# Two-layer graph network: a chunk's neighbour term moved among the next unit's pairs, its later stages spread

**Trace summary.** The page is one execution under the profiler, slowest core; times in us unless marked ns, Lnnn a source line. Parts: engine busy times, 40 slices in busy tenths (PEclk is TensorE's granted clock), DMA queues, the critical chain, the costliest instruction groups (busy, mean ns, idle before and its releaser), DMA issues.

```text
span 694.0 us, 13992 instructions
## 1 busy us (share of the span) xinstructions
PE 585.3 (84%) x4979; PEld 488.0 (70%) x4979; DVE 453.8 (65%) x1495; ACT 361.5 (52%) x630; POOL 490.8 (71%) x512
## 2 busy tenths in 40 slices
PE   1089879797879869899999999999898998889864
PEld 0069778686868747688778888887686886767754
DVE  6798788687787578865556675676555656555224
ACT  3566456383646511565656585475455555555213
POOL 9587777776462777767777777777777777777740
PEclk9999999999999979999899999999898999999975
DMA  6311131131222234222322323332232223222212
GB/s 158 96 35 39 40 69 40 39 69 39 51 50 77 41 70 99 56 62 65 79 72 63 70 70 85 70 72 68 64 68 66 65 67 67 66 63 67 57 28 69
DMA packets 41445, 44.93 MB, mean 65 GB/s; under 512 B 26374, under 2 KB 29630, under 8 KB 41370
## 3 DMA queue, kind: packets, MB, share of 16 engines
q0 software_dynamic: 15360, 23.62, 17.4%
q1 hardware_dynamic: 21677, 12.71, 7.1%
q10 hardware_dynamic: 4333, 7.62, 3.2%
HBM read 39.41 MB, written 4.51 MB: 63 GB/s over the span
## 4 chain that ended last, share of the span: by engine, by line
PE 28%; POOL 25%; issue 10%; DVE 5%; ACT 1%; DMA 1%; DVEq 1%; POOLq 0%; ACTq 0%
POOL rows L632 25%; PE psum L1471 11%; PE psum L1404 5%; PE psum L1424 4%; PE psum L1488 3%; PE psum L1445 1%; DVE shared L776 1%; PE psum L1456 1%; PE psum L1698 1%; PE psum L1628 1%; DVE shared L758 1%; DMA pulled_src<-pulled_sources 1%; DVEq L866 1%; DVE shared L854 1%; ACT pull_distance L1283 1%
## 5 line engine op out<-in xcount | busy, mean ns | idle before, releaser
L632 POOL DMA_INDIRECT rows<-feature_table,src_idx x318 | 310.3, 976 | 99.3 <-issue 95.2
L1471 PE MATMUL psum<-h_parts,shared 125*128 125x288 bf16 x1650 | 217.2, 292 | 1.3 <-DVE message L821 1.3
L1471 PEld LDWEIGHTS psum<-h_parts,shared 125*128 125x128 f16 x1650 | 164.8, 100 | 48.5 <-issue 4.4
L540 POOL DMA_INDIRECT rows<-feature_table,src_idx x130 | 128.3, 987 | 53.2 <-issue 42.6
L1268 ACT ACTIVATE message<-message 128x384 f32<-128x384 f32 x96 | 49.2, 520 | 126.2 <-DVE message L793 114.8
L1628 PE MATMUL psum<-h_parts_space,shared 125*121 125x291 bf16 x650 | 113.1, 302 | 0.0
L1180 ACT CAST shared<-psum 125x550 f16<-125x550 f32 x156 | 94.5, 626 | 31.3 <-PE psum L1615 26.3
L854 DVE TENSOR_SCALAR shared<-centred_src,constants_sb 125x384 f16<-125x384 f16 (+2 forms) x432 | 107.9, 325 | 2.9 <-PE psum L1471 2.0
L1283 ACT ACTIVATE pull_distance<-centred_src,constants_sb 125x384 f16<-125x384 f16 (+1 forms) x192 | 96.9, 575 | 23.5 <-DVE centred_src L836 20.4
L1615 PE MATMUL psum<-shared 128*128 128x275 f16 x286 | 64.4, 303 | 41.0 <-DVE shared L776 23.7
L793 DVE TENSOR_TENSOR message<-rows,psum 128x384 f32<-128x384 f32 x96 | 42.2, 481 | 79.9 <-DMA rows<-feature_table,src_idx 69.9
(11 more groups left out here) (125 smaller groups left out, 520.3 us busy)
## 6 DMA issues: line engine op xcount, KB each, us to landing
rows<-feature_table,src_idx POOLq DMA_INDIRECT x448, 2.5
edges<-edge_attr SPq DMA_DIRECT2D x104, 64.0 KB
pulled_src<-pulled_sources ACTq DMA_DIRECT2D x24, 187.5 KB
x_sb<-early_sources ACTq DMA_DIRECT2D x4, 500.0 KB
feature_table<-h SPq DMA_DIRECT2D x6, 210.0 KB
x_sb<-x SPq DMA_DIRECT2D x3, 210.0 KB
early_table<-h SPq DMA_DIRECT2D x3, 210.0 KB
out<-x_mid SPq DMA_DIRECT2D x3, 210.0 KB
```

What stands on the lines that cost most here:

```text
L540: nc.gpsimd.indirect_dma_start(out=rows[:, u % RING, j, 0:FEAT], out_offset=None, in_=tables[0], in_offset=bass.IndirectOffsetOnAxis(ap=sr ...
L632: nc.gpsimd.indirect_dma_start(out=rows[:, slot, j, 0:FEAT], out_offset=None, in_=table, in_offset=bass.IndirectOffsetOnAxis(ap=index[:, t ...
L1471: last = nc.tensor.matmul(psum[:, bank, 0:3 * FEAT], pull_onehot[set_of(group) % 2][:, b, tile * TILE:(tile + 1) * TILE], h1_parts[:, b].r ...
```

**Timings so far.**

- profiled execution: 695.79 us, span 694.0 us
- TensorE busy: 585.3 us (84%)
- VectorE busy: 453.8 us (65%)
- ScalarE busy: 361.5 us (52%)
- GpSimd busy: 490.8 us (71%)
- chain that ended last: PE 28%, POOL 25%, issue 10%, DVE 5%

**Task.**

```python
h = jnp.maximum(_layernorm(x), 0.0)
agg = segment_sum(h[src], dst)                       # layer 0
deg = where(deg == 0, 1, deg)
x = x + agg / deg[:, None] @ W.T + h @ B.T
h = jnp.maximum(_layernorm(x), 0.0)
aggr = segment_sum(relu(h[src] + edge_attr @ We + be), dst)   # layer 1
g = relu((h + aggr) @ W1 + b1) @ W2 + b2
x = x + relu((g - mean(g, 0)) * rsqrt(var(g, 0) + 1e-5) * gamma + beta)
```

**Patch.** A chunk's neighbour term goes from the end of its unit to behind the third pair of the next unit. Statistics, normalisation and the splits follow one step after another, ScalarE's parts between its copies of counts. On VectorE the one-hots are cut into places and keys, and the two additions of a step stand apart, the dense one a step later. The self terms take the steps without a neighbour term, so that the early sources of layer 1 are loaded after unit 24 instead of 20. The end of the layer has an order of its own.

```diff
+for c in range(N_CHUNKS - 1):
+    AUX_MID[CHUNK_PERIODS[c] + 1].append(("neigh", c))
+free_steps = [u for u in range(1, PERIODS) if not AUX_MID[u]]
...
-        AUX_FIRST[1 + 3 * c + part].append(use)
-for c in range(N_CHUNKS - 1):
-    AUX_LAST[CHUNK_PERIODS[c]].append(("neigh", c))
+        AUX_FIRST[free_steps[3 * c + part]].append(use)
...
-        AUX_LAST[CHUNK_PERIODS[c] + 2 + half].append(("turned1", c, half))
+        AUX_LAST[CHUNK_PERIODS[c] + 4 + half].append(("turned1", c, half))
...
 # VectorE
             def period_step(u):
-                for half in range(2):
-                    if u + 1 < PERIODS:
-                        unit_onehots(u + 1, half)
-                use_aux(AUX_FIRST[u])
-                if u > 0:
-                    reduce_unit(u - 1)
+                loaded = chunks_with_neigh_at(u - 1) + chunks_with_neigh_at(u - 2)
+                if u > 0:
+                    add_gathered(u - 1)
+                unit_places(u + 1, 0)
+                if u > 1:
+                    add_dense(u - 2)
+                if chunks_with_neigh_at(u):
+                    complete_sums()
+                for c in chunks_with_neigh_at(u - 1):
+                    statistics(x_mid, c)
+                for c in chunks_with_neigh_at(u - 2):
+                    finish_features(c, general=False)
+                unit_keys(u + 1, 0)
                 if u + 1 < PERIODS:
                     gathered_onehot(u + 1)
-                later_stages(u)
-                add_gathered(u)
+                if not loaded:
+                    unit_places(u + 1, 1)
                 if u > 0:
-                    add_dense(u - 1)
-                if u == PERIODS - 1:
-                    onehots_of(0, range(EARLY_BLOCKS, BLOCKS))
-                    reduce_unit(u)
-                    add_dense(u)
-                if u in CHUNK_PERIODS or u == PERIODS - 1:
-                    complete_sums()
-                use_aux(AUX_LAST[u])
+                    unit_combine(u - 1)
+                    use_aux(AUX_MID[u])
+                    reduce_unit(u - 1)
+                if loaded:
+                    unit_places(u + 1, 1)
+                split_chunks(u)
+                unit_keys(u + 1, 1)
+                use_aux(AUX_FIRST[u])
+
+            def last_sums():
+                last = PERIODS - 1
+                onehots_of(0, range(EARLY_BLOCKS, BLOCKS))
+                add_gathered(last)
+                add_dense(last - 1)
+                unit_combine(last)
+                for c in chunks_with_neigh_at(last):
+                    statistics(x_mid, c)
+                reduce_unit(last)
+                for c in chunks_with_neigh_at(last):
+                    finish_features(c, general=False)
+                add_dense(last)
+                complete_sums()
...
 # ScalarE
+            def stage_after_pair(u, pair):
+                if pair == 0:
+                    for i in range(3):
+                        for c in chunks_with_neigh_at(u - 3 - i):
+                            h1_round(i, c)
+                if pair == PAIRS - 2:
+                    for c in chunks_with_neigh_at(u - 1):
+                        deviations(1, c)
+                for c in chunks_with_neigh_at(u - 2):
+                    if pair == PAIRS // 2:
+                        act.wait_ge(std_inv, N_CHUNKS + c + 1)
+                    own = CHUNKS[c][DVE_BLOCKS:]
+                    of_pair = {PAIRS // 2: own[0:1], PAIRS // 2 + 1: own[1:2], PAIRS - 1: own[2:]}
+                    for b in of_pair.get(pair, ()):
+                        last = normalise_block(x_mid, b)
+                    if pair == PAIRS - 1:
+                        last.then_inc(h_act, 1)
...
                     for pair in range(PAIRS):
                         copy_counts(u, pair)
+                        stage_after_pair(u, pair)
...
-                    later_stages(u)
...
 # TensorE
                         multiply_blocks(u - 1, pair_blocks(pair))
+                    if pair == PAIRS // 2 - 1:
+                        for use in AUX_MID[u]:
+                            use_aux(use, AUX_USES)
```

More of the change, by code:

```diff
@@ L88 @@
 EARLY_CHUNKS = CHUNK_BOUNDS.index(EARLY_BLOCKS)
+AUX_MID = [[] for _ in range(PERIODS)]
 AUX_FIRST = [[] for _ in range(PERIODS)]
 AUX_LAST = [[] for _ in range(PERIODS)]
+for c in range(N_CHUNKS - 1):
+    AUX_MID[CHUNK_PERIODS[c] + 1].append(("neigh", c))
+free_steps = [u for u in range(1, PERIODS) if not AUX_MID[u]]
 for c in range(N_CHUNKS):
     for part, use in enumerate((("turned", c, 0), ("turned", c, 1), ("self", c))):
-        AUX_FIRST[1 + 3 * c + part].append(use)
-for c in range(N_CHUNKS - 1):
-    AUX_LAST[CHUNK_PERIODS[c]].append(("neigh", c))
-EARLY_TURNED = [c for c in range(N_CHUNKS) if CHUNK_PERIODS[c] + 3 < PERIODS]
+        AUX_FIRST[free_steps[3 * c + part]].append(use)
+EARLY_TURNED = [c for c in range(N_CHUNKS) if CHUNK_PERIODS[c] + 5 < PERIODS]
 for c in EARLY_TURNED:
     for half in range(2):
-        AUX_LAST[CHUNK_PERIODS[c] + 2 + half].append(("turned1", c, half))
+        AUX_LAST[CHUNK_PERIODS[c] + 4 + half].append(("turned1", c, half))
 LATE_TURNED = [(c, half) for c in range(len(EARLY_TURNED), N_CHUNKS) for half in range(2)]
-AUX_USES = [use for u in range(PERIODS) for use in AUX_FIRST[u] + AUX_LAST[u]] + [("neigh", N_CHUNKS - 1)]
+AUX_USES = [use for u in range(PERIODS) for use in AUX_MID[u] + AUX_FIRST[u] + AUX_LAST[u]] + [("neigh", N_CHUNKS - 1)]
 GENERAL_AUX_USES = [use for c in range(N_CHUNKS) for use in (("turned", c, 0), ("turned", c, 1), ("self", c))
@@ L115, in chunks_with_neigh_at @@
 def chunks_with_neigh_at(step):
-    return [c for c in range(N_CHUNKS - 1) if CHUNK_PERIODS[c] == step]
+    return [c for c in range(N_CHUNKS - 1) if CHUNK_PERIODS[c] + 1 == step]
 DVE_BLOCKS = 1
@@ L764, in make_onehot, with tiles_of, unit_places, unit_keys @@
                 return compare(made[:], numbers_ps[:, 0:WINDOW], dst_of_edge)
-            def unit_onehots(u, half):
-                first = u * PERIOD
-                tiles = slice(HALF_UNIT, UNIT) if half else slice(0, HALF_UNIT)
+            def tiles_of(half):
+                return slice(HALF_UNIT, UNIT) if half else slice(0, HALF_UNIT)
+            def unit_places(u, half):
+                if u >= PERIODS:
+                    return
                 if u > 1:
                     dve.wait_ge(counted, PAIRS * (u - 1))
+                tiles = tiles_of(half)
                 compare(lo_onehot[:, u % 2, tiles], numbers_ps[:, 0:TILE],
-                        lo[:, first + tiles.start:first + tiles.stop])
-                for j in range(tiles.start, tiles.stop):
+                        lo[:, u * PERIOD + tiles.start:u * PERIOD + tiles.stop])
+            def unit_keys(u, half):
+                if u >= PERIODS:
+                    return
+                for j in range(UNIT)[tiles_of(half)]:
                     last = nc.vector.tensor_scalar(key_onehot[:, u % 2, j], key_numbers[:],
-                                                   key[:, first + j:first + j + 1], None, ALU.is_equal)
+                                                   key[:, u * PERIOD + j:u * PERIOD + j + 1], None, ALU.is_equal)
                 last.then_inc(key_onehot_ready, 1)
@@ L886, in add_gathered, with unit_combine, reduce_unit @@
                 add_window(0, start, window_ps[0][:, 0:GATHERED_WINDOW]).then_inc(gathered_added, 1)
-            def reduce_unit(u):
+            def unit_combine(u):
                 nc.vector.tensor_scalar(combine[:], slot_columns[0:SLOTS_OF_UNIT], slot_starts[:, u:u + 1], None,
                                         ALU.is_equal)
+            def reduce_unit(u):
                 dve.wait_ge(dense_done, u + 1)
@@ L911, in use_aux, with split_chunks @@
                         update_features(use[1])
-            def later_stages(step):
-                for c in chunks_with_neigh_at(step - 1):
-                    finish_features(c, general=False)
[L917 to L922, removed]
-                for half in range(2):
-                    if u + 1 < PERIODS:
-                        unit_onehots(u + 1, half)
-                use_aux(AUX_FIRST[u])
-                if u > 0:
-                    reduce_unit(u - 1)
+            def split_chunks(step):
+                for i in range(2):
+                    for c in chunks_with_neigh_at(step - 3 - i):
+                        split_h1(i, c)
@@ new lines, in period_step @@
+            def period_step(u):
+                loaded = chunks_with_neigh_at(u - 1) + chunks_with_neigh_at(u - 2)
[9 more added lines that the diff above has]
+                for c in chunks_with_neigh_at(u - 2):
+                    finish_features(c, general=False)
+                unit_keys(u + 1, 0)
@@ L942, in period_step @@
-                use_aux(AUX_LAST[u])
+                    unit_combine(u - 1)
[19 more added lines that the diff above has]
+                complete_sums()
+                split_chunks(last + 3)
```

(33 more changed lines are left out.)

**Forecast.** GpSimd's gathers behind the early table were taken to set the end: -13 - 2 + 11 = -4 us for that table, 3 us fewer later waits, -7 in all, 6 taken: 689 us, range 680 to 697.

**Outcome.** Run time went down by 3.7%.

The changed kernel took 669.52 us (median of 4 runs, 668.22 to 671.66) against 694.81 us, a ratio of 0.9633 with a 95% interval of 0.9607 to 0.9660: 25.3 us faster, well below the forecast range of 680 to 697 us. The profiled execution took 670.24 us, with a span of 668.4 us.

The account below looks back on a forecast made before the run.

Parts of the forecast that it names:

- The path that sets the end: GpSimd behind layer 0: early gathers start at 219.86 us on the early table, then 32 + 318 gathers run nearly without a stop.
- 4.1 us of later waits: GpSimd's waits for VectorE before the 318 gathers of layer 1; 3 us of them were to go.
- Two units later cost 11 us: Chunk 3's normalisation goes from unit 21 to 23: 12.4 us at 6.2 us a unit, taken as 11.
- What TensorE gets back: TensorE's waits in layer 0 before chunk 3's features: 24 us counted, 13 us expected back, as VectorE's chunk work stays.
- 2 us more for the additions: VectorE's additions set apart in layer 0: 2 us sooner for the early table, on top of the 13.
- some 15: End of layer 0: claimed to come some 15 us earlier, letting TensorE run further ahead in layer 1.
- way to slower: VectorE stays the limit, only 4 us of waits return, two later units cost 11: 699 us; slower given 0.15.

**Why the direction was right and the size wrong.**

**The main cause.** The kernel became 25.3 us faster because TensorE stopped waiting in layer 0: from 50 us on, its waits for ScalarE's copies of counts, at the neighbour terms and for the reduced sums fell from 32.1 to 4.2 us, the last reduction came 35.5 us sooner (211.5 instead of 247.0 us), and GpSimd, which sets the end, started the gathers of layer 1 21.1 us sooner. Two parts of the change bring this about: a chunk's stages in new places, and VectorE's order of a unit. Most of the gain was seen with neither alone. With the chunk stages in their new places, but VectorE's additions together and its one-hots in one piece as before, the kernel took 689.1 us, 7.0 us of gain. Of VectorE's order in the old kernel, the additions apart gave 4.5 us, and half of the keys behind the reduction lost 3.4 us. That sums to 8 us; the other 17 us were seen only with the parts together. How much of them comes of the parts' need for each other is not shown: VectorE's whole new order was not tried in the old kernel, and in the 689.1 us run the gathered one-hot, the statistics and the normalisation stood ahead of the reduction, unlike in the old kernel; TensorE waited 22.8 us there for the reduced sums, against 6.9 us before.

**The path that sets the end: right, but what starts it changed.** The prediction held that GpSimd, from the early gathers on, issues 350 gathers nearly without a stop, and that only their start and 4.1 us of later waits count. The start moved by 21.1 us, the waits of the 318 gathers fell from 4.1 to 0.6 us: 24.6 of the 25.6 us by which the span fell. The prediction let the early table set that start; in the changed kernel GpSimd's own gathers of layer 0 set it.

**Two units later cost 11 us: right.** The 21st reduction, which came just ahead of chunk 3's normalisation in the kernel before, starts at 176.33 us instead of 211.18, 34.9 us sooner, and chunk 3's rows are written 24.7 us sooner; the difference, 10.2 us, is the price of the later place in the order. With VectorE's additions together and its one-hots in one piece, this price ate nearly all: the 21st reduction came at 195.80 us, 15.4 us sooner, and the write 1.3 us sooner.

**What TensorE gets back: the step that failed.** The prediction counted 24 us of waits ahead of chunk 3 and let only 13 of them come back, "as VectorE's own work on a chunk stays", with 2 us more for the additions. From the first reduction to the 21st, 34.9 us came back instead of these 15: 162.1 us before, 127.2 us after. Of them 24.3 us are time in which TensorE stood still, 25.8 us before and 1.5 us after, so nearly all of the waits went and not half. The other 10.6 us are TensorE's busy time, 136.3 us before and 125.7 us after for the same work (1091 and 1090 products on record), a term that the prediction left out. The granted clock of the stretch was 0.96 before and 1.00 after; how much of the 10.6 us the clock has was not separated. Layer 0's last reduction came 35.5 us sooner where the prediction had some 15.

VectorE's work did stay, 124.9 us before and 119.3 us after for these 20 units, but it was no bar. In the same 160 us (length, busy and count of PE, PEld, DVE, ACT, POOL, then the granted TensorE clock, DMA share, GB/s; the kernel before, then the changed one) TensorE and VectorE both got through more:

```profile
50.00:210.00 160.00, 134.25 (x1072) 122.29 (x1071) 124.05 (x447) 88.29 (x161) 111.47 (x116) 0.96 0.22 48
50.00:210.00 160.00, 154.71 (x1308) 145.04 (x1307) 145.66 (x539) 103.24 (x192) 122.20 (x125) 0.98 0.26 57
```

What changed is what stands ahead of the reduction and of the copies that TensorE waits for. Shorter windows of the changed kernel show both engines at work:

```profile
50.00:84.00 34.00, 34.00 (x301) 32.60 (x300) 30.23 (x107) 21.84 (x36) 26.08 (x27) 1.00 0.19 39
84.00:97.00 13.00, 13.00 (x114) 12.31 (x113) 12.69 (x55) 8.95 (x17) 9.64 (x12) 1.00 0.19 39
...
165.00:198.00 33.00, 32.45 (x277) 29.88 (x275) 31.43 (x118) 23.17 (x46) 25.30 (x26) 1.00 0.31 67
```

The second window holds the first chunk's stages: VectorE is busy 12.69 of 13 us and TensorE all of it. In the same stretch of the kernel before, around its first chunk, the engines had this:

```profile
84.00:97.00 13.00, 9.16 (x65) 8.31 (x66) 8.75 (x38) 4.69 (x10) 9.95 (x11) 0.87 0.18 40
```

VectorE itself was idle for 4.25 of these 13 us, so it was not a full engine but one link of a serial chain: additions, drain, neighbour term, update, statistics, square root, and only then the copies of counts that TensorE wanted. In the kernel before, ScalarE waited 9.06 us for the statistics, and TensorE then 2.64 us for the copies behind the square root:

```profile
89.73 0.30 ACT L1130 ACTIVATE rstd<-mean_var,eps_col 125x5 f32<-125x5 f32 x1 [9.06 <-DVE mean_var L654]
...
90.64 0.56 PE L1615 MATMUL psum<-shared 128*128 128x275 f16 x2 [2.64 <-ACT shared L1180]
```

The prediction took a chain for a limit of throughput.

**The place of the second half of the one-hots: the wrong sign.** The prediction's way to slower was that half of the keys, now behind the reduction, would keep VectorE the limit. The runs show the opposite in the changed kernel: with the second half of the one-hots made wholly ahead of the reduction it took 677.2 us, 18.4 us of gain instead of 25.3, and TensorE waited 14.6 us for the reduced sums instead of 1.5. As the order of work in the traces reads, behind the reduction this work falls into the time in which TensorE has the rest of the scatter and the next unit's first pairs to do; ahead of it, it stands together with a chunk's update, statistics or normalisation in TensorE's way.

**The additions apart: 2 us, between what two runs gave.** Alone in the old kernel they gave 4.5 us; together again in the changed kernel they cost 0.8 us of the gain, with intervals that overlap.

**The neighbour term's place.** Put back at the end of its unit, with the two additions ahead of it and the rest of the change kept, it cost 8.5 us of the gain, and TensorE waited 11.4 us at it instead of 2.7. The square root behind the fifth pair of the next unit, alone in the old kernel, gave 10.5 us: ScalarE's copies no longer queued behind it, and TensorE's waits for them fell from 16.9 to 4.8 us.

**Why 34.9 us became 25.3.** 10.2 us went into the two later units. Another 3.6 us of the early table's lead (24.7 - 21.1) were lost, as GpSimd was still busy with its own gathers of layer 0 until 198.4 us; ahead of its 130 gathers there, no idle time is left that another engine released, where 10.6 us were before. So the start came 21.1 us sooner, and the 3.5 us of later waits come on top. That GpSimd is now the limit is read from the trace and from the run with the additions together, in which a write of chunk 3's rows 4.0 us later cost 0.8 us of the gain; no run took gathers away.

The Trainium skill, "Perfetto Trace Analysis", "Identifying the Most-Contended Engine", judges GpSimd by its busy share and TensorE by its floating-point rate against the peak and the busy share of its weight loads, and has the highest improved first. Before the change the busy shares of GpSimd and of the weight loads were 71% and 70%, nearly level. The trace agrees that GpSimd sets the end, but shows it nearer to its full pace than 71% reads: a gather takes 0.95 us and the next starts 0.30 us later, so that at full pace GpSimd shows 0.95 / 1.25 = 76%. The same page, "Optimization Strategy", advises to find the gaps of an engine within a stretch, see what releases it, and let that start sooner; here the trace agrees, as the 32.1 us of TensorE's waits named all three links that the change moved.

**What stays open.** Why half of the keys behind the reduction makes the old kernel slower (its first chunk's unit and the next took 23.8 us instead of 20.0) was not followed further, nor how the 17 us split among the parts. In the runs in which GpSimd waits for the early table, 4.4 to 7.0 us lie between the start of the write of chunk 3's rows and the first early gather (6.3 us before), and what stretches this was not followed, so gains of a few us are not all chunk 3's. The new order of the layer's end and the later load of the early sources were not tried apart.

**What to carry to other kernels.**

Where an engine waits on another that is not full, look for a serial chain before calling it a limit of throughput: count the busy time in the very stretch that stalls. In a loop over two engines, put ahead of the value that the other engine waits for only the work that it needs, and let the work for the next turn follow it. Parts of such a change can be worth little or less than nothing alone, so a trial of one part does not tell the value of the whole.

**What the runs showed of the hardware that was not expected.**

A chunk's stall costs more than its wait. The granted clock in the window from 84 to 97 us was 0.87 before and 1.00 after. In the kernel before, TensorE stood still from 88.0 to 90.6 us, and from 91.5 to 94.0 us the granted clock was 0.50, the lower of the two levels of 1.2 and 2.4 GHz; pairs of count products that take 0.40 us took up to 0.67 us there:

```profile
87.09 0.40 PE L1615 MATMUL psum<-shared 128*128 128x275 f16 x2
...
91.96 0.67 PE L1615 MATMUL psum<-shared 128*128 128x275 f16 x2
```

Over the whole execution 6.3 us of TensorE's busy time went (585.3 to 579.0 us) with the same 4979 products.

In the kernel before, the second of two adjacent additions on VectorE mostly started 0.63 us after the first had ended; the 50 additions from 50 to 247 us had 22.6 us of idle time ahead of them, and the 50 from 50 to 212 us in the changed kernel, with other work between them, 1.3 us. Adjacency alone does not make this gap: with the additions together again in the changed kernel the 50 had 6.9 us ahead of them, and the second mostly started within 0.2 us of the first's end (0.19 us at 88.88 us). What else it takes was not found.
